# Cutting attention's exponential in four and issuing all weight loads from SyncE, in a BitNet-style attention and feed-forward layer

## The chip, the cores and the metric

The kernel runs on one Trainium2 chip, on all 8 cores. Each core computes one element of a batch of 8 by itself. The metric is the device time of the slowest core in microseconds (us). Engines are called PE (TensorE), DVE (VectorE), ACT (ScalarE), POOL (GpSimd) and SP (SyncE). DMAs are issued by SP, ACT or POOL and run on 16 DMA engines that a core's queues share.

## The reference

```python
xn = layernorm(x)                                   # x: 8 x 2048 x 2048, one 2048 x 2048 per core
# attention: 16 query heads, 4 key/value heads of 128, RoPE, causal
xqkv = quant_input(xn) @ wqkv.T                     # quant_input: rows to 8-bit integers and back
scores = where(causal, q @ k.T / sqrt(128), -inf)
out = softmax(scores) @ v
out = out * rsqrt(mean(out * out) + 1e-5) * norm_w
s = quant_input(out) @ wo.T
# feed-forward with ternary weights: round(w / mean|w|) clipped to -1, 0, 1
h = silu(bit_linear(xn, w_gate)) * bit_linear(xn, w_up)      # 2048 -> 8192
h = rms_norm(h, ln_weight)
x + s * silu(bit_linear(h, w_down))                 # 8192 -> 2048
```

## The kernel before

The program is written as a plan: `Plan.do` and `Plan.dma` append an operation to the list of one engine, with the semaphore counts that it waits for, and `emit` writes out each list in the order in which the calls were made. So each engine runs strictly in the order of the code, and an instruction that waits holds up all that its engine has behind it. A DMA is an entry in the list of the engine that issues it, and its waits are that engine's. `Plan.dma` also makes each DMA wait until the DMA that last used its semaphore has landed; SP and POOL rotate over four semaphores each, ACT over two. On DVE and ACT each instruction also waits for the engine's own previous one (line 128); where an operation asks for a drain, a drain and a no-op follow, and the no-op raises the semaphore (lines 132 and 133).

The stages, one after the other on each core:

1. Layer norm and quantization of x, transposed into `qxf` (from line 440 on), and the projection to q, k and v (line 576) with RoPE. Queries go to `qf` in HBM, keys to `kf`.
2. Attention in 4 blocks of 512 query rows (`qb`), each with 16 heads. Head h of block qb loads its queries (`tok_qf`, 128 KB, on SP, double-buffered, free again when the score matmuls of the head before last are done). Then, for each of the qb+1 groups of 4 key chunks, PE computes four score matmuls of 512 columns (line 680) into the four PSUM banks of `quad`, and ACT takes one exponential over all 2048 columns (line 688), which waits for all four matmuls and frees all four banks. After the last group DVE masks the diagonal part (line 698), PE multiplies by v (line 708), DVE normalizes (lines 716 and 719).
3. Between the heads the code calls `drive_w(7)`. It advances a generator that prepares the ternary weights, `phase_w_gen`, by seven steps. For each of the three weights (gate `wgT`, up `wuT`, down `wdT`) a summing pass of 64 pieces of 1 MB reads the weight and sums its absolute values (DVE, line 351, 2.3 us a piece), and a ternary pass of 64 pieces reads it again, makes it ternary (DVE, lines 390, 394 and 397, 4.9 us a piece) and stores it from POOL as `tg`, `tu` or `td`. Two buffers alternate; the load of a piece (`tok_d`, lines 346 and 384, issued by ACT) waits for DVE's use of the piece before the last. The three weights take 390 steps, so heads 0 to 55 of the 64 carry pieces: the gate weight up to the first heads of block 1, the up weight up to the middle of block 2, the down weight up to the middle of block 3.
4. After each block: normalization, quantization, and the output projection (line 816).
5. The feed-forward part, in 4 quarters of 512 rows. The gate/up stage has 16 blocks of 512 columns (`ob`). Each loads two halves of `tg` (1 MB each, on SP) and two of `tu` (1 MB each, on ACT) into single buffers. The gate halves wait for the last gate matmul of the block before, the up halves for its last up matmul. For each of four row tiles PE then runs 16 gate matmuls (line 908) and 16 up matmuls (line 916), half of them on each 1 MB half; ACT takes a Silu (line 928), DVE a product (line 933). Then h is normalized, quantized and transposed, and the down projection (line 1060) reads `td` in slices of 2 MB, even ones on SP, odd ones on ACT, in the two buffers that held `tg` and `tu`. At the end of a quarter x and the attention's result `sA` are loaded again on SP, combined (lines 1094 and 1097) and stored.

Of the kernel before, what the change touches and what calls it, by code (L numbers as in the profile page):

```python
# [9 lines left out]
ACT = mybir.ActivationFunctionType  # L10
# [20 lines left out]
ENGS = ("sync", "gpsimd", "tensor", "vector", "scalar")  # L31
SEM_OF = {"sync": "sd", "gpsimd": "sg", "tensor": "st", "vector": "sv", "scalar": "ss"}
DMA_SEMS = {"sync": ["da0", "da1", "da2", "da3"],
            "gpsimd": ["ga0", "ga1", "ga2", "ga3"],
            "scalar": ["ca0", "ca1"]}
ALL_SEMS = (["st", "sv", "ss", "sd", "sg"] + DMA_SEMS["sync"]
            + DMA_SEMS["gpsimd"] + DMA_SEMS["scalar"])


class Arena:  # L40
# [29 lines left out]
class Plan:  # L70
    def __init__(self, nc):
        self.nc = nc
        self.ops = {e: [] for e in ENGS}
        self.cnt = {s_: 0 for s_ in ALL_SEMS}
        self.rr = {"sync": 0, "gpsimd": 0, "scalar": 0}
        self.maxw = {e: {} for e in ENGS}

    def _waits(self, eng, waits):
# [38 lines left out]
    def emit(self, block, sems):  # L117
        def runner(eng_name):
            chain = eng_name in ("vector", "scalar")
            own = SEM_OF.get(eng_name)  # L120

            def body(e):
                prev = 0
                for (fn, waits, tok, drain, incn) in self.ops[eng_name]:
                    for (sem, val) in waits:
                        e.wait_ge(sems[sem], val)
                    if chain and prev > 0:
                        e.wait_ge(sems[own], prev)
                    inst = fn(e)
                    if tok is not None:  # L130
                        if drain:
                            e.drain()
                            e.nop().then_inc(sems[tok[0]], incn)  # L133
                        else:
                            inst.then_inc(sems[tok[0]], incn)
                        if chain and incn == 1:
                            prev = tok[1]
                    elif drain:
                        e.drain()
            return body  # L140

        block.sync(runner("sync"))
        block.gpsimd(runner("gpsimd"))
        block.tensor(runner("tensor"))
        block.vector(runner("vector"))
        block.scalar(runner("scalar"))
# [16 lines left out]
def build_program(debug=False, phases=5, p2_qbs=4, p3_qs=4):  # L163
# [37 lines left out]
    s128bc = nc.alloc_sbuf_tensor("s128bc", [128, 1], F32)  # L201
# [25 lines left out]
    AB = Arena(nc, "ab", BF16, 69632)  # L227
# [111 lines left out]
    def phase_w_gen(wT, tern_d, nrows_chunks, wide, col_mc, col_s, done_sink):  # L339
# [5 lines left out]
        wsrc = wT.rearrange("(c p) n -> c p n", p=128)  # L345
        for i in range(npieces):
            ch, pc = divmod(i, npieces_per_chunk)
            tok_d = p.dma("scalar", AF.ap(wb_off + (i % 2) * WP, WP),
                          wsrc[ch][:, pc * WP:(pc + 1) * WP],
                          waits=[red_tok[i % 2]] + (bar_w1 if i < 2 else []))  # L350
            red_tok[i % 2] = p.do("vector", lambda e, i=i: e.reduce_sum(  # L351
                wacc.ap()[:, i:i + 1], AF.ap(wb_off + (i % 2) * WP, WP),
                axis=AX.X, apply_absolute_value=True), waits=[tok_d], inc=True,
                drain=False)
            yield
# [27 lines left out]
        out_tok = [None, None]  # L383
        for i in range(npieces):
            ch, pc = divmod(i, npieces_per_chunk)
            tok_d = p.dma("scalar", AF.ap(wb2 + (i % 2) * WP, WP),
                          wsrc[ch][:, pc * WP:(pc + 1) * WP],
                          waits=[use_tok[i % 2]] + ((bar_w2 + [tv3]) if i < 2 else []))
            sap = wsc.ap()[:, col_s:col_s + 1]
# [254 lines left out]
    if phases >= 3:  # L644
# [21 lines left out]
        for qb in range(p2_qbs):  # L666
            nch = 4 * (qb + 1)
            pv_done = []
            for h in range(NH):
# [6 lines left out]
                for grp in range(qb + 1):  # L676
                    mm_toks = []
                    for cc in range(4):
                        c = grp * 4 + cc
                        tmm = p.do("tensor", lambda e, c=c, cc=cc, g=g, hh=hh: e.matmul(  # L680
                            quad_ap(cc),
                            AB.ap(kf_off + g * 2048 + c * 128, 128),
                            AB.ap(qft_off + (hh % 2) * 512, 512),
                            start=True, stop=True),
                            waits=[tok_qf, tok_kf, quad_tok[cc]], inc=True)
                        mm_toks.append(tmm)
                    qf_tok[hh % 2] = mm_toks[-1]
                    texp = p.do("scalar", lambda e, grp=grp: e.activation(  # L688
                        AB.ap(probs_off + grp * 2048, 2048), quad.ap(),
                        ACT.Exp, scale=s128bc.ap()),  # L690
                        waits=mm_toks + [probs_guard, t_s128], inc=True, drain=True)
                    exp_toks.append(texp)
                    for cc in range(4):
                        quad_tok[cc] = texp
                def _mask(e, qb=qb):
                    r = None
# [150 lines left out]
    if phases >= 4:  # L847
# [31 lines left out]
        for Q in range(p3_qs):  # L879
# [6 lines left out]
            for ob in range(NF):  # L886
                tok_g = []
                tok_u = []
                for hf in range(2):
# [4 lines left out]
                        .rearrange("(c p) n -> p c n", p=128),  # L894
                        waits=[wgt_tok[0]] + (tern_done + p2_last if Q == 0 and ob == 0 else [])))
                    tok_u.append(p.dma(
                        "scalar", AB.t.ap()[:, wu_off + hf * 8 * 512:wu_off + (hf + 1) * 8 * 512]
                        .rearrange("p (c n) -> p c n", n=512),
                        tu_d[hf * 1024:(hf + 1) * 1024, ob * 512:(ob + 1) * 512]
                        .rearrange("(c p) n -> p c n", p=128),  # L900
# [144 lines left out]
            for ob in range(4):  # L1045
                dmm_last = [None] * 4
                for sl in range(4):
                    buf = wg_off if sl % 2 == 0 else wu_off
                    tok_td = p.dma(("sync", "scalar")[sl % 2],
                                   AB.t.ap()[:, buf:buf + NF * 512]  # L1050
                                   .rearrange("p (c n) -> p c n", n=512),
                                   td_d[sl * 2048:(sl + 1) * 2048, ob * 512:(ob + 1) * 512]
# [92 lines left out]
```

## Time and profile before

| | us |
|---|---|
| median of 2 runs (9400.91 and 9442.76) | 9421.83 |
| the profiled execution: its own time | 9472.3 |
| its span, first to last instruction of the slowest core (core 3) | 9470.7 |
| spans of all cores | 9426.3 to 9470.7 |
| attention with all that lies between, roughly 1560 to 4965 of the span | 3405 |
| feed-forward part, roughly from 4965 to the end | 4505 |
| mean granted TensorE clock, as a share of 2.4 GHz | 0.727 to 0.734 |

In a row of a timeline the first number is the start in us from the start of the span, the second the length of the (merged) group; then engine, line of the kernel, operation, result and operands, how many instructions were merged, and in brackets the idle time of the engine before it with what ended that idle time. SPq and ACTq are the queues of instructions of SP and ACT; a DMA there is the issue and not the transfer.

### The profile page before, as it was taken

Reading aid. Unit: us, or ns where it says so; the run is one execution under the profiler, and the core shown is the slowest. Engines: PE = TensorE matmul, PEld = TensorE weight load, DVE = VectorE, ACT = ScalarE, POOL = GpSimd, SP = SyncE. Lnnn points to the kernel's source line nnn. Section 1 sums busy time; section 2 is a strip of 40 time slices with the busy share of each in tenths; the row PEclk is TensorE's granted clock in tenths of the full one; section 3 lists DMA queues with packets and bytes.
Section 4 is the critical chain, followed back from the end, with each engine's and each line's share of the span. In section 5 each row is a group of like instructions: output and inputs, shape, how many; then the busy total and the mean of one; then the engine's idle time right before and its main releaser. Section 6 shows DMA issues by size and latency. Waiting matters only on the chain.

```text
span 9470.7 us, 64946 instructions; the slowest of 8 cores (9426.3 to 9470.7 us)
## 1 busy us (share of the span) xinstructions
PE 4597.5 (49%) x19950; PEld 2008.8 (21%) x19950; DVE 3610.8 (38%) x5307; ACT 755.3 (8%) x722; POOL 182.8 (2%) x274
## 2 busy tenths in 40 slices
PE   1134444102211412142448846788376882968637
PEld 0011111001110111111213312333132330423213
DVE  6733333675556365636330043000620007010260
ACT  1000000000010011101200010000100001000100
POOL 0000000000000000000000000000000000000000
PEclk9987776556555655565668966799588885989858
DMA  1020003674666365446323312433034330343204
GB/s 50 34 62 18 18 18 122 222 219 99 200 220 199 84 202 203 160 112 202 91 62 107 125 45 71 146 118 119 27 106 152 107 110 15 129 138 125 80 27 151
DMA packets 562087, 1064.11 MB, mean 112 GB/s; under 512 B 17619, under 2 KB 472275, under 8 KB 506323
## 3 DMA queue, kind: packets, MB, share of 16 engines
q10 hardware_dynamic: 254464, 604.01, 19.9%
q1 hardware_dynamic: 224372, 262.47, 8.8%
q0 software_dynamic: 82912, 193.48, 7.5%
q8 instruction: 168, 2.75, 0.1%
q14 instruction: 171, 1.40, 0.1%
HBM read 963.94 MB, written 144.70 MB: 117 GB/s over the span
## 4 chain that ended last, share of the span: by engine, by line
PE 40%; DVE 26%; DMA 23%; issue 6%; ACT 3%; DVEq 1%; ACTq 1%; SPq 0%; POOL 0%; POOLq 0%
PE quad L1060 10%; PE quad L916 9%; PE quad L908 8%; DMA ab<-tu 5%; PE quad L576 5%; DVE ab L397 3%; DVE wacc L351 2%; PE quad L816 2%; DMA tu<-ab 2%; DMA tg<-ab 2%; ACT ab L688 2%; DMA ab<-tg 2%; DMA ab<-woT 2%; DMA af<-wuT 2%; DMA af<-wgT 2%
## 5 line engine op out<-in xcount | busy, mean ns | idle before, releaser
L908 PE MATMUL quad<-ab 128*128 128x512 bf16 x4096 | 1048.9, 412 | 436.7 <-DMA ab<-tg 436.5
L916 PE MATMUL quad<-ab 128*128 128x512 bf16 x4096 | 975.6, 391 | 57.5 <-DMA ab<-tu 56.5
L933 DVE SCALAR_TENSOR_TENSOR ab<-quad,c_au,ab 128x512 bf16<-128x512 f32 x256 | 192.2, 751 | 2114.8 <-PE quad L916 2114.8
L1060 PE MATMUL quad<-ab 128*128 128x512 bf16 x4096 | 921.7, 390 | 2.7 <-DVEq L1041 2.7
L680 PE MATMUL quad<-ab 128*128 128x512 bf16 x640 | 262.2, 554 | 1186.0 <-ACTq L133 1172.4
L908 PEld LDWEIGHTS quad<-ab 128*128 128x128 bf16 x4096 | 415.0, 103 | 1034.0 <-issue 696.5
L688 ACT ACTIVATE ab<-quad,s128bc 128x2048 bf16<-128x2048 f32 x160 | 314.7, 1967 | 3610.1 <-PE quad L680 1767.5
L351 DVE TENSOR_REDUCE wacc<-af 128x1 f32<-128x2048 f32 x192 | 438.9, 2286 | 313.6 <-DMA af<-wuT 107.2
L576 PE MATMUL quad<-ab 128*128 128x512 bf16 x1536 | 474.5, 479 | 162.8 <-DMA ab<-wqkvT 162.8
L916 PEld LDWEIGHTS quad<-ab 128*128 128x128 bf16 x4096 | 404.7, 100 | 597.3 <-issue 227.0
L708 PE MATMUL pva<-ab 128*128 128x129 bf16 x1280 | 150.3, 298 | 780.8 <-DVE ab L698 771.0
L1060 PEld LDWEIGHTS quad<-ab 128*128 128x128 bf16 x4096 | 409.1, 100 | 514.0 <-issue 108.5
L1023 PE MATMUL tra<-identb,ab 128*128 128x128 bf16 x512 | 135.6, 265 | 782.9 <-DVE ab L1014 683.5
L397 DVE SCALAR_TENSOR_TENSOR ab<-ab 128x2048 bf16<-128x2048 bf16 x192 | 440.1, 2292 | 20.1
L1094 DVE TENSOR_TENSOR ab<-ab 128x2048 bf16<-128x2048 bf16 x16 | 19.6, 1225 | 1056.5 <-ACTq L133 927.0
L390 DVE TENSOR_SCALAR ab<-af,wsc 128x2048 bf16<-128x2048 f32 x192 | 247.1, 1287 | 288.5 <-DMA tu<-ab 97.1
L928 ACT ACTIVATE ab<-quad,c_ag 128x512 bf16<-128x512 f32 x256 | 175.9, 687 | 2232.0 <-PE quad L908 1876.6
L680 PEld LDWEIGHTS quad<-ab 128*128 128x128 bf16 x640 | 69.3, 123 | 1327.5 <-issue 1318.4
L816 PE MATMUL quad<-ab 128*128 128x512 bf16 x1024 | 266.2, 426 | 140.8 <-DMA ab<-woT 140.8
L708 PEld LDWEIGHTS pva<-ab 128*128 128x128 bf16 x1280 | 123.5, 137 | 844.6 <-issue 844.6
L576 PEld LDWEIGHTS quad<-ab 128*128 128x128 bf16 x1536 | 179.3, 119 | 423.4 <-issue 335.0
L592 DVE TENSOR_SCALAR af<-quad,c_ax 128x512 f32<-128x512 f32 x80 | 60.1, 751 | 513.9 <-PE quad L576 513.9
(174 smaller groups left out, 3606.3 us busy)
## 6 DMA issues: line engine op xcount, KB each, us to landing
af<-wgT ACTq DMA_DIRECT2D x128, 1024.0 KB, 5.9
af<-wuT ACTq DMA_DIRECT2D x128, 1024.0 KB, 6.3
af<-wdT ACTq DMA_DIRECT2D x128, 1024.0 KB, 6.4
ab<-tu ACTq DMA_DIRECT2D x128, 1024.0 KB, 9.9
ab<-tg SPq DMA_DIRECT2D x128, 1024.0 KB, 8.7
ab<-td SPq DMA_DIRECT2D x32, 2048.0 KB, 8.1
ab<-td ACTq DMA_DIRECT2D x32, 2048.0 KB, 8.2
af<-x SPq DMA_DIRECT2D x32, 1024.0 KB, 6.5
```

The lines of the kernel that those rows point to most:

```text
L351: red_tok[i % 2] = p.do("vector", lambda e, i=i: e.reduce_sum(wacc.ap()[:, i:i + 1], AF.ap(wb_off + (i % 2) * WP, WP), axis=AX.X, apply_ab ...
L390: p.do("vector", lambda e, i=i, sap=sap: e.tensor_scalar(AB.ap(t1o, WP), AF.ap(wb2 + (i % 2) * WP, WP), sap, 0.5, ALU.mult, ALU.is_ge), wa ...
L397: use_tok[i % 2] = tvq = p.do("vector", lambda e, i=i: e.scalar_tensor_tensor(AB.ap(too + (i % 2) * WP, WP), AB.ap(t1o, WP), -1.0, AB.ap(t ...
L576: tm = p.do("tensor", lambda e, f=f, ti=ti, m=m, qi=qi: e.matmul(quad_ap(qi), qxf_ap(f, ti * 128, 128), AB.ap(wkb_off + (m % 2) * NF * 512 ...
L680: tmm = p.do("tensor", lambda e, c=c, cc=cc, g=g, hh=hh: e.matmul(quad_ap(cc), AB.ap(kf_off + g * 2048 + c * 128, 128), AB.ap(qft_off + (h ...
L688: texp = p.do("scalar", lambda e, grp=grp: e.activation(AB.ap(probs_off + grp * 2048, 2048), quad.ap(), ACT.Exp, scale=s128bc.ap()), waits ...
L708: tmm = p.do("tensor", lambda e, c=c, j=j, g=g, pvp=pvp, nch=nch: e.matmul(pvp.ap()[:, 0:129], AB.ap(probs_off + c * 512 + j * 128, 128), ...
L816: tmm = p.do("tensor", lambda e, f=f, j=j, ob=ob, qi=qi: e.matmul(quad_ap(qi), AB.ap(qof_off + j * 2048 + f * 128, 128), AB.ap(wo_off + f ...
L908: tg_mm = p.do("tensor", lambda e, f=f, ti=ti, gi=gi: e.matmul(quad_ap(gi), AB.ap(qxq_off + f * 512 + ti * 128, 128), AB.ap(wg_off + f * 5 ...
L916: tu_mm = p.do("tensor", lambda e, f=f, ti=ti, ui=ui: e.matmul(quad_ap(ui), AB.ap(qxq_off + f * 512 + ti * 128, 128), AB.ap(wu_off + f * 5 ...
L933: e.scalar_tensor_tensor(AB.ap(hq_off + ti * DI + ob * 512, 512), quad_ap(ui), st_au.ap()[:, tt:tt + 1], sg, ALU.mult, ALU.mult),
L1060: "tensor", lambda e, f=f, ti=ti, fg=fg, buf=buf: e.matmul(quad_ap(ti), AB.ap(hq_off + ti * DI + fg * 128, 128), AB.ap(buf + f * 512, 512) ...
```

## The change

It has two parts.

The exponential over 2048 columns becomes four of 512 columns, one for each PSUM bank. Each waits only for its own score matmul, and frees its own bank. The mask still waits for the last of them.

All loads that ACT issued are issued by SP: the weight pieces of both passes, the up halves in the gate/up stage, and the odd slices of the down projection. ACT then issues no DMA, its two DMA semaphores go, and the condition in `emit` that kept DMAs out of ACT's own chain goes with them. The calls stay where they are in the code, so the loads now stand in SP's list between the loads that SP had before.

```diff
@@ Plan.emit @@
-                        if chain and incn == 1:
+                        if chain:
                             prev = tok[1]
@@ phase_w_gen, summing pass; the ternary pass is changed alike @@
-            tok_d = p.dma("scalar", AF.ap(wb_off + (i % 2) * WP, WP),
+            tok_d = p.dma("sync", AF.ap(wb_off + (i % 2) * WP, WP),
                           wsrc[ch][:, pc * WP:(pc + 1) * WP],
                           waits=[red_tok[i % 2]] + (bar_w1 if i < 2 else []))
@@ attention @@
-                    texp = p.do("scalar", lambda e, grp=grp: e.activation(
-                        AB.ap(probs_off + grp * 2048, 2048), quad.ap(),
-                        ACT.Exp, scale=s128bc.ap()),
-                        waits=mm_toks + [probs_guard, t_s128], inc=True, drain=True)
-                    exp_toks.append(texp)
                     for cc in range(4):
+                        texp = p.do("scalar", lambda e, grp=grp, cc=cc: e.activation(
+                            AB.ap(probs_off + grp * 2048 + cc * 512, 512),
+                            quad.ap()[:, cc * 512:(cc + 1) * 512],
+                            ACT.Exp, scale=s128bc.ap()),
+                            waits=[mm_toks[cc], probs_guard, t_s128],
+                            inc=True, drain=True)
+                        exp_toks.append(texp)
                         quad_tok[cc] = texp
@@ gate/up stage @@
                     tok_u.append(p.dma(
-                        "scalar", AB.t.ap()[:, wu_off + hf * 8 * 512:wu_off + (hf + 1) * 8 * 512]
+                        "sync", AB.t.ap()[:, wu_off + hf * 8 * 512:wu_off + (hf + 1) * 8 * 512]
@@ down projection @@
-                    tok_td = p.dma(("sync", "scalar")[sl % 2],
+                    tok_td = p.dma("sync",
```

In the rows of the order below, a row is one instruction (or some alike, with x), with what it waits for in brackets: `st`, `sv` and `ss` are the semaphores of PE, DVE and ACT, `da0` to `da3` those of SP's DMAs, `ca0` and `ca1` those of ACT's. `wgT` is a weight piece, `qf` the queries of a head.

ACT in block 0 of attention, before: the pieces of one head stand between its exponential and the next head's.

```order
L688 ACTIVATE ab<-quad,s128bc 128x2048 [waits st,ss]
L133 NO_OP
L113 DMA af<-wgT 128x2048 [waits sv,ca1,ss]
L113 DMA af<-wgT 128x2048 [waits sv,ca0,ss]
L113 DMA af<-wgT 128x2048 [waits sv,ca1,ss]
L113 DMA af<-wgT 128x2048 [waits sv,ca0,ss]
L113 DMA af<-wgT 128x2048 [waits sv,ca1,ss]
L113 DMA af<-wgT 128x2048 [waits sv,ca0,ss]
L113 DMA af<-wgT 128x2048 [waits sv,ca1,ss]
L688 ACTIVATE ab<-quad,s128bc 128x2048 [waits st,ss]
```

SP at the same place had nothing but query loads before; now the pieces stand between two of them.

```order
L111 DMA ab<-qf 128x512 [waits da1]
L111 DMA af<-wgT 128x2048 [waits sv,da2]
L111 DMA af<-wgT 128x2048 [waits sv,da3]
L111 DMA af<-wgT 128x2048 [waits sv,da0]
L111 DMA af<-wgT 128x2048 [waits sv,da1]
L111 DMA af<-wgT 128x2048 [waits sv,da2]
L111 DMA af<-wgT 128x2048 [waits sv,da3]
L111 DMA af<-wgT 128x2048 [waits sv,da0]
L111 DMA ab<-qf 128x512 [waits da1]
```

The next head's query load moved from a list of its own to a place behind all seven pieces, and ACT's list now holds only exponentials there.

SP in the gate/up stage, before: the two halves of `tg` for a block, the first of which waits for PE. ACT had the two halves of `tu`.

```order
L113 DMA ab<-tg 128x8x512 [waits st,da2]
L113 DMA ab<-tg 128x8x512 [waits da3]
L113 DMA ab<-tg 128x8x512 [waits st,da0]
L113 DMA ab<-tg 128x8x512 [waits da1]
```

SP at this place now, two blocks.

```order
L111 DMA ab<-tg 128x8x512 [waits st,da2]
L111 DMA ab<-tu 128x8x512 [waits st,da3]
L111 DMA ab<-tg 128x8x512 [waits da0]
L111 DMA ab<-tu 128x8x512 [waits da1]
L111 DMA ab<-tg 128x8x512 [waits st,da2]
L111 DMA ab<-tu 128x8x512 [waits st,da3]
L111 DMA ab<-tg 128x8x512 [waits da0]
L111 DMA ab<-tu 128x8x512 [waits da1]
```

The second half of `tg` moved behind the first half of `tu`, which has a wait for PE of its own.

## Rows read from the trace of the kernel before

**Rows 1.** The page's busy time by engine, with the share of the span.

```profile
PE 4597.5 (49%) x19950; PEld 2008.8 (21%) x19950; DVE 3610.8 (38%) x5307; ACT 755.3 (8%) x722; POOL 182.8 (2%) x274
```

**Rows 2.** List of waits: engine, line, waited for, us in total, times, longest.

```profile
PE quad L680 <- ACTq L133: 1172.4, 96, 38.0
```

**Rows 3.** Timeline of a head of block 0 in the summing pass.

```profile
1689.32 27.24 ACTq L113 DMA_DIRECT2D af<-wgT  x7
...
1716.88 1.97 ACT L688 ACTIVATE ab<-quad,s128bc 128x2048 bf16<-128x2048 f32 x1 [29.04 <-DVE wacc L351]
...
1721.69 2.29 DVE L351 TENSOR_REDUCE wacc<-af 128x1 f32<-128x2048 f32 x1 [1.19 <-DMA af<-wgT]
1724.09 1.43 DVE L698 TENSOR_TENSOR ab<-ab,maskb 128x512 bf16<-128x512 bf16 x4
```

**Rows 4.** Timeline of a head of block 2 in the summing pass.

```profile
3596.31 3.57 ACTq L113 DMA_DIRECT2D af<-wdT  x2
...
3605.93 2.29 DVE L351 TENSOR_REDUCE wacc<-af 128x1 f32<-128x2048 f32 x1 [1.97 <-DMA af<-wdT]
...
3608.59 1.97 ACT L688 ACTIVATE ab<-quad,s128bc 128x2048 bf16<-128x2048 f32 x1 [2.23 <-PE quad L680]
3610.79 1.43 DVE L698 TENSOR_TENSOR ab<-ab,maskb 128x512 bf16<-128x512 bf16 x4 [2.57 <-ACTq L133]
```

**Rows 5.** Timeline: last exponential and mask, block 1 summing, block 2 ternary.

```profile
2645.96 1.97 ACT L688 ACTIVATE ab<-quad,s128bc 128x2048 bf16<-128x2048 f32 x1 [2.23 <-PE quad L680]
...
2648.50 1.43 DVE L698 TENSOR_TENSOR ab<-ab,maskb 128x512 bf16<-128x512 bf16 x4
...
3315.99 1.97 ACT L688 ACTIVATE ab<-quad,s128bc 128x2048 bf16<-128x2048 f32 x1 [2.23 <-PE quad L680]
...
3320.34 0.76 DVE L698 TENSOR_TENSOR ab<-ab,maskb 128x512 bf16<-128x512 bf16 x2
```

**Rows 6.** Waits of DVE, stretches 3560 to 3918 and 4140 to 4585 us.

```profile
DVE ab L698 <- ACTq L133: 22.5, 9, 2.8
...
DVE ab L698 <- ACTq L133: 35.3, 8, 15.4
```

**Rows 7.** Timeline: start of a gate/up block with TensorE's clock partly lowered.

```profile
5172.81 78.22 SPq L113 DMA_DIRECT2D ab<-tg  x6
...
5177.07 1.00 ACTq L113 DMA_DIRECT2D ab<-tu  x2
...
5179.23 2.26 PE L908 MATMUL quad<-ab 128*128 128x512 bf16 x8 [2.36 <-DMA ab<-tg]
5182.37 2.26 PE L908 MATMUL quad<-ab 128*128 128x512 bf16 x8 [0.88 <-DMA ab<-tg]
...
5185.25 2.26 PE L916 MATMUL quad<-ab 128*128 128x512 bf16 x8 [0.62 <-DMA ab<-tu]
5188.05 2.26 PE L916 MATMUL quad<-ab 128*128 128x512 bf16 x8 [0.54 <-DMA ab<-tu]
```

**Rows 8.** The page's DMA issues: KB each, median us from issue to landing.

```profile
ab<-qf SPq DMA_DIRECT2D x64, 128.0 KB, 3.2
```

**Rows 9.** Timeline of ACT: a Silu of 512 columns, two squares in a row.

```profile
5526.21 0.69 ACT L928 ACTIVATE ab<-quad,c_ag 128x512 bf16<-128x512 f32 x1 [6.22 <-PE quad L908]
...
5534.51 3.62 ACT L954 ACTIVATE sqscr<-ab 128x4096 bf16<-128x4096 bf16 x1 [0.20 <-ACTq L133]
```

**Rows 10.** Timeline: start of a gate/up block at full clock.

```profile
5284.65 0.98 SPq L113 DMA_DIRECT2D ab<-tg  x2
...
5288.16 1.03 ACTq L113 DMA_DIRECT2D ab<-tu  x2
...
5290.97 3.36 PE L908 MATMUL quad<-ab 128*128 128x512 bf16 x8 [3.01 <-DMA ab<-tg]
...
5299.78 1.89 PE L916 MATMUL quad<-ab 128*128 128x512 bf16 x8 [0.91 <-DMA ab<-tu]
```

**Rows 11.** The page's costliest groups: busy, mean ns, idle before, releaser.

```profile
L1060 PE MATMUL quad<-ab 128*128 128x512 bf16 x4096 | 921.7, 390 | 2.7 <-DVEq L1041 2.7
```

More of the change, by code:

```diff
@@ L33 @@
 DMA_SEMS = {"sync": ["da0", "da1", "da2", "da3"],
[L34 to L37, printed above, removed]
+            "gpsimd": ["ga0", "ga1", "ga2", "ga3"]}
+ALL_SEMS = ["st", "sv", "ss", "sd", "sg"] + DMA_SEMS["sync"] + DMA_SEMS["gpsimd"]
 class Arena:
@@ L74, in __init__ @@
         self.cnt = {s_: 0 for s_ in ALL_SEMS}
-        self.rr = {"sync": 0, "gpsimd": 0, "scalar": 0}
+        self.rr = {"sync": 0, "gpsimd": 0}
         self.maxw = {e: {} for e in ENGS}
@@ L385, in phase_w_gen @@
             ch, pc = divmod(i, npieces_per_chunk)
-            tok_d = p.dma("scalar", AF.ap(wb2 + (i % 2) * WP, WP),
+            tok_d = p.dma("sync", AF.ap(wb2 + (i % 2) * WP, WP),
                           wsrc[ch][:, pc * WP:(pc + 1) * WP],
```

## The prediction, made before the changed kernel ran

> **What bounds the kernel now.** I read the page's busy shares first, then the list of waits, then the timeline of single heads and single weight blocks, because no engine is busy for even half of the span: PE 49%, DVE 38%, ACT 8% [rows 1]. So the time lies in round trips, and a change of order is worth what it does to them. The list of waits names the largest that matters here: PE's score matmuls wait 1172 us in all for ACT's exponentials [rows 2].
>
> In attention, DVE sets the pace of a head: it works through seven weight pieces, and the next head's mask is queued behind them. Blocks are query blocks of 512 rows, from 0 to 3. Take a head of block 0 (one group of four key chunks) [rows 3]. ACT issues the head's seventh piece, called W7 here, until E = 1689.32+27.24 = 1716.56. Only then comes the next head's exponential, 1716.88 to 1718.85. Piece W7 is reduced from 1721.69, after a DMA wait, and the mask starts at 1724.09. The exponential is ready 5.2 us before the mask wants it: that is its cover. In block 1 the last exponential ends at 2647.93 and the mask starts at 2648.50, a cover of about 0.5 us; in block 2's ternary pass it ends at 3317.96 and the mask starts at 3320.34, 2.3 us [rows 5]. In block 2's summing pass there is none: E = 3599.88, three exponentials 4.19 us apart, the last starts at 3608.59, and DVE idles 2.57 us before the mask [rows 4]. The masks of that stretch wait 22.5 us over 9 heads, those of block 3 (with pieces) 35.3 us over 8, one of them 15.4 [rows 6].
>
> In the feed-forward part PE is the bound, and each of the 64 gate/up blocks begins with a stall on DMA: the gate halves are asked for at 5172.81, the up halves at 5177.07 when PE finishes the old up matmuls, and PE starts its four half groups of 8 matmuls at 5179.23, 5182.37, 5185.25 and 5188.05 [rows 7]. So the first 1 MB takes 6.4 us from issue, and each further one lands 2.8 to 3.1 us after the one before, whichever queue it came from.
>
> **The change, part by part.**
>
> *Weight pieces move from ACT to SP.* The loads themselves are issued under the same conditions (the DVE instruction that frees the buffer), so the pieces come no earlier. What changes is what stands behind them. Before, it was the next head's exponential; the `qf` load of 128 KB ran on an idle SP a whole head ahead. Now `qf` of head h+1 is SP's next entry after W7 of head h. It is issued right after E, its data is behind W7's 1 MB, PE cannot begin the scores until it lands, and ACT waits for PE. W7 is on DVE 5.1 us after E in rows 3 and 6.05 us after E (3605.93) in rows 4. I take 5.3, nearer to the first (my choice), and 0.4 for the extra eighth of a megabyte at 2.9 us per MB: `qf` lands at E+5.7. The bounds: E+3.3, if it lands as when alone (3.2 us [rows 8]) and passes W7, and E+7.2, if it lands like a second large load, some 1.5 us later than I take.
>
> The Trainium skill, page "DMA: Bandwidth & Descriptors", section "Queues, rings and completion order", says that each DMA engine takes a ring's descriptors in ring order, and round-robins between the rows of different issuers. This trace agrees where two loads share SP: the second gate half, issued 0.45 us after the first, comes 3.1 us later. By that rule the E+3.3 bound would be out of reach.
>
> *The exponential is cut in four.* One of 512 columns takes 0.69 us, as the Silu of the same shape does [rows 9], and the next one follows after the drain, the no-op and a semaphore in 0.20 us, as between the two squares of L951 and L954 [rows 9]: 0.89 us per chunk, 3.56 per group, against 4.19 before. The first one starts after one score matmul instead of four: the four with their semaphores fill 4.19-1.97 = 2.2 us, so I put one at 0.7. ACT stays the slower side, so PE's next matmul into a freed bank is hidden.
>
> *Sum per head.* With n groups, the last exponential ended at E+2.3+4.19(n-1) before: 2.3, 6.5, 10.7, 14.9. After, it ends at E+5.7+0.7+3.56n-0.2: 9.8, 13.3, 16.9, 20.4. It is later by 7.5, 6.8, 6.2 and 5.5 us, less the cover:
> - 9 heads of block 0 in the summing pass: 7.5-5.2 = 2.3 each, 21 us.
> - the ternary heads of block 0 and most of block 1: DVE works 4.9 us on a piece instead of 2.3, and two pieces stand behind W7's issue, so the cover is some 5.2 us more than in the summing pass: 10.4 in block 0, which hides all, and 5.7 in block 1, where 1.1 us sticks out, 7 us over six heads.
> - 9 heads of block 1 in the summing pass: 6.3 each, 57 us.
> - 5 ternary heads of block 2: 3.9 each, 19 us; 10 summing heads: about 6.0, 60 us.
> - 8 heads of block 3 with pieces: 5.5 each, 44 us.
> - The last 7 heads and the first of each block have no pieces ahead of `qf`. There only the split acts: a gain of 0.63 us per group where PE is at 2.4 GHz, none where ACT was already back to back; I put it at nothing.
>
> That is 208 us; I take 210. By the lower bound of `qf` each is 2.4 us less: 107 us. By the upper one, 1.5 more on some 43 heads: 275 us.
>
> *Up halves move from ACT to SP.* The order of issue becomes gate 0, up 0, gate 1, up 1, where up 0 waits for the last up matmul. Before, both gate halves were asked for while PE still ran the 16 old up matmuls. Now gate 1 stands behind up 0's wait. In rows 7: gate 0 at 5172.81 lands as before. Up 0 at 5177.07 lands 6.4 us later at 5183.5, gate 1 at 5186.4, up 1 at 5189.3. PE has done gate 0's 8 matmuls at 5181.5 and stalls to 5186.4. Three half groups of 2.26 us follow without a stall and end at 5193.2, where they ended at 5188.05+2.26 = 5190.3: 2.9 us lost. In the block at full clock [rows 10] the old up matmuls take 3.5 us: up 0 lands at 5288.16+6.3 = 5294.5, gate 1 at 5297.4, three half groups of 1.89 end at 5303.1, against 5299.78+1.89 = 5301.7: 1.4 us. With a quarter of 60 blocks of the first kind that is 60 x (0.25x2.9+0.75x1.4) = 107 us.
>
> There is a second part. Right after the stall, 8 matmuls took 3.36 us instead of 1.89 [rows 10]: nearly twice as long, as at 1.2 GHz in place of 2.4. Now that slow stretch mostly falls into a wait for the next megabyte and costs nothing. With a second stall of about 5 us, followed by three half groups that nothing hides, such a stretch costs 1.5 us. If it comes each time it is 90 us; I take half, 45. Together 150 us. Bounds: 50 (no second slow stretch, and PE, which rests more, is at 2.4 GHz in the blocks that now run below it), and 275 (1.5 us each time, and all blocks like rows 7).
>
> *The rest.* The first block of each of the four quarters gets gate 1 one megabyte later: 2 to 3 us each, 10 us. The down-projection's loads alternate between buffers and each waits for matmuls 17 us or more ahead of its use; in one queue they keep that order, and PE's wait there is now 2.7 us in all [rows 11]: nothing. The reload of `x` and `sA` is now behind one more down load, still a whole slice early: nothing. An issue costs SP 0.33 us, hidden.
>
> The sum is 210+150+10 = 370 us over the profiled execution: 9472+370 = 9842. That execution stood 50.5 us above the median of the runs, 9421.8, so the forecast for the median is 9421.8+370, about 9790 us, 3.9% slower.
>
> **Rivals.**
> - *Not slower: the exponential is set free.* ACT no longer holds the exponential behind seven DMA issues. If the scores were ready, it would run in mid-head, and DVE's waits at the masks would go: 22.5 and 35.3-15.4, 42 us. The feed-forward part would stay. That gives 9380. It decides by one point: whether `qf` of the next head is landed before W7 is issued. SP's order says that it isn't issued before.
> - *Same within 2%: the late transfers find cover.* `qf` overlaps W7 and lands at E+3.3, 107 us; gate 1 comes early enough that only its first stall is moved, and the clock that PE gains by resting pays for it, some 10 us: 9540. Speaking for it: all queues end on the same 16 DMA engines. Against it: rows 7, where the fourth megabyte lands 15 us after the first issue, in whatever order.
> - *Much slower.* The second slow stretch comes in each block, and blocks cost like rows 7 plus 1.5 us: 275, with `qf` at its upper bound 275 and 10: 9980.
>
> The Trainium skill, same page, section "Issuing engines are not separate DMA queues", says that issuing from several engines only saves the sequencer's time to issue. By it alone the 544 moved loads cost SP 0.33 us each, all hidden, and only the split of the exponential would act: no slower than before. The trace agrees as to the bandwidth (the same spacing across queues, rows 7), but has nothing on what stands behind a waiting entry.
>
> **How the numbers follow.** Forecast 0.76 (its own range 9680 to 9880), much slower 0.12, cover 0.09, set free 0.03. The range takes in part of the cover case and of the much slower one: 9600 to 9930. Two per cent, 188 us, is about what a measurement of this kernel tells from no change. Faster by more than that: no case reaches it, 0.02 for what I don't see. Within it: both cover cases, 0.10. Slower: 0.88.
>
> **What would show it.** In the changed kernel's trace PE's score matmuls should wait for the load of `qf` some 5 to 6 us in each of about 45 heads, and DVE should wait for ACT before the masks of blocks 1 to 3 about 6 us a head. ACT's exponentials should be 640 of 0.69 us, 0.20 us apart. In the feed-forward part `tg` should hold PE twice per block, the second time about 5 us, and `tu` hardly at all. Scores that start well before W7 lands, or a second `tg` wait under 2 us, would prove me wrong.

## The result, and the profile after

The changed kernel took 9916.72 us (median of 11 runs, 9886.89 to 9943.33), beside 9435.09 us for the kernel before in the same comparisons: a ratio of 1.0511, with a 95% interval of 1.0487 to 1.0535. That is some 480 us, or 5.1%, slower. The forecast was 370 us slower: the direction and the whole range (9600 to 9930) held, and the size was short by nearly a quarter. The time lies above the 9680 to 9880 that the forecast case gave itself, and nearer to the 9980 of the rival "much slower" than to the 9790 of the forecast.

The page of the profile after has these lines for those of [rows 1] and for the groups that the prediction speaks of. In the changed code L678 is the score matmul and L687 the exponential; the mask is still L698 and the gate matmul L908.

```profile
PE 4691.7 (47%) x19950; PEld 2029.3 (20%) x19950; DVE 3610.2 (36%) x5307; ACT 880.5 (9%) x1202; POOL 181.1 (2%) x274
...
L908 PE MATMUL quad<-ab 128*128 128x512 bf16 x4096 | 1101.3, 426 | 613.7 <-DMA ab<-tg 613.7
L678 PE MATMUL quad<-ab 128*128 128x512 bf16 x640 | 318.2, 568 | 1849.5 <-DMA ab<-qf 1712.3
...
L687 ACT ACTIVATE ab<-quad,s128bc 128x512 bf16<-128x512 f32 x640 | 439.9, 687 | 3820.3 <-PE quad L678 3665.2
...
L698 DVE TENSOR_TENSOR ab<-ab,maskb 128x512 bf16<-128x512 bf16 x256 | 91.6, 420 | 466.4 <-ACTq L131 465.8
```

Before, the gate matmuls and the mask had these lines (page, list of waits).

```profile
L908 PE MATMUL quad<-ab 128*128 128x512 bf16 x4096 | 1048.9, 412 | 436.7 <-DMA ab<-tg 436.5
```

```profile
DVE ab L698 <- ACTq L133: 190.0, 28, 15.4
```

DVE does the same work (3610 us), so the added time is waiting. PE's score matmuls, which waited for ACT in [rows 2], now wait for the load of `qf`. Most of those 1712 us cost nothing, since PE has nothing else to do while DVE works on the pieces. The part that costs shows at the mask: DVE waits there 466 us for ACT, where it waited 190 before. The gate matmuls wait 614 us for `tg`, where they waited 437.

A head of block 2 in the summing pass, the counterpart of [rows 4], reads like this.

```profile
3758.72 15.36 SPq L111 DMA_DIRECT2D af<-wdT  x5
...
3774.18 0.38 SPq L111 DMA_DIRECT2D ab<-qf  x1
...
3778.83 2.29 DVE L349 TENSOR_REDUCE wacc<-af 128x1 f32<-128x2048 f32 x1 [2.10 <-DMA af<-wdT]
3779.12 2.29 PE L678 MATMUL quad<-ab 128*128 128x512 bf16 x5 [23.71 <-DMA ab<-qf]
3779.86 0.69 ACT L687 ACTIVATE ab<-quad,s128bc 128x512 bf16<-128x512 f32 x1 [31.25 <-PE quad L678]
3780.80 0.69 ACT L687 ACTIVATE ab<-quad,s128bc 128x512 bf16<-128x512 f32 x1 [0.26 <-ACTq L131]
```

W7's issue ends at E = 3774.08, `qf` is issued next, and PE starts the scores 0.3 us after DVE starts W7's sum: E+5.0. The exponentials then follow 0.95 us apart, with a gap of 0.26 us and not the 0.20 of [rows 9].

A gate/up block, the counterpart of [rows 7] and [rows 10].

```profile
5809.13 0.36 SPq L111 DMA_DIRECT2D ab<-tg  x1
...
5812.59 0.36 SPq L111 DMA_DIRECT2D ab<-tu  x1
...
5813.04 0.53 SPq L111 DMA_DIRECT2D ab<-tg  x1
5813.67 1.52 SPq L111 DMA_DIRECT2D ab<-tu  x1
5814.93 3.02 PE L908 MATMUL quad<-ab 128*128 128x512 bf16 x8 [2.49 <-DMA ab<-tg]
5822.35 3.56 PE L908 MATMUL quad<-ab 128*128 128x512 bf16 x8 [4.41 <-DMA ab<-tg]
5825.72 3.65 PE L916 MATMUL quad<-ab 128*128 128x512 bf16 x16
```

The second gate half is issued 3.9 us after the first, when the up half ahead of it has had its wait. PE stalls twice, 2.5 and 4.4 us, and not at all for `tu`. The 8 matmuls after the second stall take 3.56 us, where 1.89 is full speed. The profile's row for that stretch (busy time of PE, PEld, DVE, ACT and POOL, then granted clock, DMA share, GB/s) gives a granted clock of 0.52, so nearly all of it ran at 1.2 GHz; in the 7.1 us behind it the clock is 1.00.

```profile
5822.35:5825.90 3.55, 3.54 (x9) 1.27 (x10) 0.00 (x0) 0.00 (x0) 0.00 (x0) 0.52 0.32 102
```

To see where the time came from, I took the distance from mask to mask per head, and DVE's idle time within it, from the instruction records (means over cores 1, 3, 5 and 7, in us):

| heads | before | after | changed by | idle before masks, before and after |
|---|---|---|---|---|
| block 0, summing | 32.7 | 34.2 | +1.5 | 0, 2.6 |
| block 0, ternary | 51.2 | 52.8 | +1.6 | 0, 0 |
| block 1, summing | 33.2 | 38.8 | +5.6 | 0, 6.5 |
| block 1, ternary | 53.1 | 55.7 | +2.6 | 0, 2.4 |
| block 2, ternary | 53.4 | 60.1 | +6.7 | 0, 6.3 |
| block 2, summing | 37.0 | 43.8 | +6.9 | 2.9, 10.2 |
| block 3, ternary | 56.0 | 65.6 | +9.6 | 2.3, 10.2 |
| block 3, without pieces | 22.8 | 23.8 | +1.0 | 14.3, 14.9 |

From the first mask of a block to its last, the four blocks of attention grew by 25, 68, 103 and 84 us (means of cores 0, 3, 5 and 7), 280 us in all. The gate/up stage grew by some 45 us a quarter (mean of the cores), 180 us in all: from the end of the old up matmuls to the end of the first row tile a block takes 16.9 us, where it took 13.8 (core 3).

### The profile page after: what moved, and what is told of

It is laid out like the page before. It is cut to its first block, busy times and chain, and to the rows that moved or that the text cites. A ratio compares the mean times of both kernels' runs of the same rounds, so it can differ in the third digit from the quotient of the medians.

```text
span 9914.5 us, 66786 instructions; the slowest of 8 cores (9824.5 to 9914.5 us)
## 1 busy us (share of the span) xinstructions
PE 4691.7 (47%) x19950; PEld 2029.3 (20%) x19950; DVE 3610.2 (36%) x5307; ACT 880.5 (9%) x1202; POOL 181.1 (2%) x274
## 4 chain that ended last, share of the span: by engine, by line
PE 40%; DVE 24%; DMA 21%; issue 7%; ACT 5%; DVEq 1%; SPq 1%; ACTq 1%; POOL 0%; POOLq 0%
PE quad L916 9%; PE quad L1060 9%; PE quad L908 9%; DMA ab<-tg 6%; PE quad L574 5%; ACT ab L687 4%; DMA ab<-qf 3%; PE quad L816 3%; DVE ab L395 2%; DMA tg<-ab 2%; DVE wacc L349 2%; DMA ab<-woT 2%; DMA ab<-wqkvT 2%; DMA tu<-ab 2%; PE pva L708 1%
## 5 line engine op out<-in xcount | busy, mean ns | idle before, releaser
L908 PE MATMUL quad<-ab 128*128 128x512 bf16 x4096 | 1101.3, 426 | 613.7 <-DMA ab<-tg 613.7
L678 PE MATMUL quad<-ab 128*128 128x512 bf16 x640 | 318.2, 568 | 1849.5 <-DMA ab<-qf 1712.3
L916 PE MATMUL quad<-ab 128*128 128x512 bf16 x4096 | 957.5, 388 | 0.0
L1060 PE MATMUL quad<-ab 128*128 128x512 bf16 x4096 | 893.6, 382 | 2.7 <-DVEq L1041 2.7
L687 ACT ACTIVATE ab<-quad,s128bc 128x512 bf16<-128x512 f32 x640 | 439.9, 687 | 3820.3 <-PE quad L678 3665.2
L908 PEld LDWEIGHTS quad<-ab 128*128 128x128 bf16 x4096 | 421.5, 105 | 1236.6 <-issue 858.0
L574 PE MATMUL quad<-ab 128*128 128x512 bf16 x1536 | 473.2, 478 | 167.1 <-DMA ab<-wqkvT 167.1
L678 PEld LDWEIGHTS quad<-ab 128*128 128x128 bf16 x640 | 66.8, 111 | 2077.0 <-issue 2074.6
L388 DVE TENSOR_SCALAR ab<-af,wsc 128x2048 bf16<-128x2048 f32 x192 | 246.9, 1286 | 304.8 <-DMA tu<-ab 97.8
L816 PE MATMUL quad<-ab 128*128 128x512 bf16 x1024 | 291.5, 456 | 139.1 <-DMA ab<-woT 139.1
L698 DVE TENSOR_TENSOR ab<-ab,maskb 128x512 bf16<-128x512 bf16 x256 | 91.6, 420 | 466.4 <-ACTq L131 465.8
L392 DVE TENSOR_SCALAR ab<-af,wsc 128x2048 bf16<-128x2048 f32 x192 | 246.9, 1286 | 20.7
```

The source lines that it names most:

```text
L388: p.do("vector", lambda e, i=i, sap=sap: e.tensor_scalar(AB.ap(t1o, WP), AF.ap(wb2 + (i % 2) * WP, WP), sap, 0.5, ALU.mult, ALU.is_ge), wa ...
L392: p.do("vector", lambda e, i=i, sap=sap: e.tensor_scalar(AB.ap(t2o, WP), AF.ap(wb2 + (i % 2) * WP, WP), sap, -0.5, ALU.mult, ALU.is_gt), i ...
L574: tm = p.do("tensor", lambda e, f=f, ti=ti, m=m, qi=qi: e.matmul(quad_ap(qi), qxf_ap(f, ti * 128, 128), AB.ap(wkb_off + (m % 2) * NF * 512 ...
L687: texp = p.do("scalar", lambda e, grp=grp, cc=cc: e.activation(AB.ap(probs_off + grp * 2048 + cc * 512, 512), quad.ap()[:, cc * 512:(cc + ...
L816: tmm = p.do("tensor", lambda e, f=f, j=j, ob=ob, qi=qi: e.matmul(quad_ap(qi), AB.ap(qof_off + j * 2048 + f * 128, 128), AB.ap(wo_off + f ...
L908: tg_mm = p.do("tensor", lambda e, f=f, ti=ti, gi=gi: e.matmul(quad_ap(gi), AB.ap(qxq_off + f * 512 + ti * 128, 128), AB.ap(wg_off + f * 5 ...
```

## The experiments

Ratios are to the kernel before, run on the same chip, with 95% intervals. "SP order" is my account: the new places in SP's list cost the time.

**One part of the change at a time.** The first four kernels are the one before with one edit each.

```diff
 split_only:  the exponential in four, as in the change; all loads stay
 pieces_only: p.dma("scalar", AF.ap(...)) -> p.dma("sync", AF.ap(...))   (both passes)
 up_only:     tok_u.append(p.dma("scalar", ...)) -> p.dma("sync", ...)
 down_only:   p.dma(("sync", "scalar")[sl % 2], ...) -> p.dma("sync", ...)
```

> The kernel before with only the exponential cut in four; all loads stay where they were. Theory A (my account: the order in SP's queue is the cost, and the split is nearly neutral): the scores are ready long before ACT is free, so the last exponential ends at E+0.33+0.95*4n-0.26 against E+2.3+4.19(n-1): 1.6, 1.2, 0.8 and 0.4 us later for n = 1 to 4, hidden in block 0 and small elsewhere, and about 0.9 us per head in the 8 heads without pieces. Sum 20 to 35 us: ratio 1.002 to 1.004. Theory B (the split is the cost: four times the fixed part of an ACTIVATE plus drain and semaphore, 480 added instructions): at least a third of the 480 us: ratio 1.015 or more.

> The kernel before with only the 384 weight-piece loads moved to SP; the exponential stays whole. Theory A (qf behind the seventh piece): the last exponential ends at E+5.0+2.1+0.1+1.97+4.19(n-1), that is E+9.2, 13.4, 17.5, 21.7, as late as with the split; the four attention blocks grow by 260 to 290 us in all: ratio 1.027 to 1.031. The gate/up stage is unchanged. Theory C (the shared DMA engines interleave the queues, so the issuing engine only matters for issue time): ratio 1.000 to 1.005.

> The kernel before with only the 128 loads of tu moved to SP. Theory A (the second gate half waits behind the first up half, which waits for PE): each of some 60 blocks grows by about 3.0 us, from 13.8 to 16.9 us between the end of the old up matmuls and the end of the first row tile; 160 to 190 us: ratio 1.017 to 1.020; attention unchanged. Theory C (only the issue time counts): 1.000.

> The kernel before with only the 32 odd slices of td moved to SP. All theories of mine: no PE wait in the down projection and no change at the quarter ends beyond 5 us: ratio 0.999 to 1.001. If the reload of x and sA, now behind one more 2 MB slice, sticks out at the ends of the quarters, 4 x 10 us: ratio 1.004.

| kernel | median us | ratio | interval |
|---|---|---|---|
| split_only | 9470.52 | 1.0050 | 1.0015 to 1.0084 |
| pieces_only | 9700.23 | 1.0286 | 1.0239 to 1.0332 |
| up_only | 9629.07 | 1.0195 | 1.0149 to 1.0241 |
| down_only | 9431.15 | 0.9997 | 0.9966 to 1.0028 |

The pieces cost 2.9%, the up halves 2.0%, the split 0.5%, the down slices nothing. The three costs add up to 5.3% where the whole change costs 5.1%. Theories B and C fall. In the trace of pieces_only the score matmuls wait for `qf` as in the changed kernel; in that of up_only only `tg` holds PE for longer. First pieces_only, then up_only, from their lists of waits:

```profile
PE quad L680 <- DMA ab<-qf: 1720.5, 54, 45.1
DVE ab L698 <- ACTq L133: 473.7, 58, 15.3
```

```profile
PE quad L908 <- DMA ab<-tg: 629.6, 128, 63.3
```

Only the split was dearer than the 20 to 35 us that I expected of it, though its interval reaches down to 14 us; there is more on it below.

**The changed kernel with the order mended.** Every load stays on SP.

```diff
 qf_first, in the loop over heads (and once for head 0 ahead of it):
+                load_qf(hh + 1)          # the load of the next head's queries
                 drive_w(7)
 gate_first:
                 for hf in range(2):
                     tok_g.append(p.dma("sync", ...))
+                for hf in range(2):
                     tok_u.append(p.dma("sync", ...))
 both_first:  the two together
 queues_only: the changed kernel with the exponential whole again
```

> The changed kernel, with the query load of head h+1 placed in SP's list ahead of head h's seven pieces. Theory A (position in SP's list is the whole attention cost): the scores are ready early, ACT is free, so the exponentials of the next head run while DVE works on the pieces, and DVE's waits at the masks vanish for all heads with pieces. Attention falls back to a little below the kernel before (minus 42 us at the masks, plus 7 to 10 us in the heads without pieces), the gate/up loss of 170 stays: ratio to the kernel before 1.012 to 1.017. Theory D (one queue for all loads is slower by itself, or the split is the cost): stays above 1.03.

> The changed kernel, with both gate halves of a block in SP's list ahead of both up halves. Theory A: the second tg wait of 4.2 us per block shrinks to about 0.8 as before, blocks fall back by 3.0 us, attention stays slow: ratio 1.030 to 1.034. Theory D (SP's single queue is slower by itself): stays at 1.045 or more.

> The changed kernel with both orders mended; every load is still issued by SP and the exponential is still in four. Theory A: both losses go and the masks wait less than in the kernel before: ratio 0.994 to 0.999. Theory D: above 1.01.

> The changed kernel with the exponential whole again (all loads on SP). Theory A: as pieces_only and up_only together, 430 to 480 us: ratio 1.046 to 1.051; within 25 us of the changed kernel. Theory B (the split is a third of the loss): ratio 1.035 or less.

| kernel | median us | ratio | interval |
|---|---|---|---|
| qf_first | 9616.06 | 1.0193 | 1.0168 to 1.0217 |
| gate_first | 9696.56 | 1.0281 | 1.0257 to 1.0305 |
| both_first | 9398.43 | 0.9958 | 0.9944 to 0.9973 |
| queues_only | 9899.08 | 1.0484 | 1.0448 to 1.0520 |

Moving two entries in SP's list takes the whole loss back, with one queue for all loads and the exponential in four: theory D falls. qf_first and gate_first came out just outside what I had written, one above (1.0193 against 1.012 to 1.017) and one below (1.0281 against 1.030 to 1.034): with one order mended, the cost of the other part alone is left, that of up_only (1.0195) and that of pieces_only (1.0286). What qf_first saves at the masks against the kernel before (152 us of waits, not 190) doesn't show in its time; the costs of the split, of which more below, are of the same size. queues_only is what pieces_only and up_only give together. In the list of waits of gate_first, `tg` and `tu` hold PE for 514 us together, where it was 493 before the change (437 and 57).

```profile
PE quad L909 <- DMA ab<-tg: 403.3, 90, 59.1
...
PE quad L917 <- DMA ab<-tu: 110.7, 123, 1.3
```

In both_first the waits of the masks are those that no order can hide, the first head of each block and the seven heads without pieces.

```profile
DVE ab L707 <- ACTq L131: 151.3, 11, 15.4
```

That is 38 us below the 190 of the kernel before, about the 42 us that my first rival had promised to a kernel in which the scores are ready when ACT is free.

**Is it the place in the queue, or the moment?** The forecast had `qf` land late because its data stand behind W7's in SP's ring. This kernel asks for `qf` in the same moment, but on ACT's queue.

```diff
-                tok_qf = p.dma("sync", AB.ap(qft_off + ...), ...,
-                               waits=[qf_tok[hh % 2]] + p1_last)
+                tok_qf = p.dma("scalar", AB.ap(qft_off + ...), ...,
+                               waits=[qf_tok[hh % 2]] + p1_last + [w_wait[0]])  # what W7 waited for
```

> The changed kernel, with the query load issued by ACT at the same moment as before, that is when the DVE instruction that releases the seventh piece is done, but in ACT's own queue beside that piece instead of behind it. It tells the queue order apart from the moment of issue. Theory E (the data stand behind the 1 MB of the piece because they share a ring; another ring is served in turn): qf lands about 3.5 us after the piece's issue instead of 5.2 to 6.5, masks wait 2 to 2.5 us less per head, some 80 to 110 us in all: ratio 1.036 to 1.041. Theory F (the DMA engines are full with the piece anyway, or only the moment of issue counts): qf lands with or just before the piece, ratio 1.047 to 1.051.

It came to 9935.93 us, ratio 1.0544 (1.0500 to 1.0588, from 2 runs): no faster than the changed kernel, and a little above what theory F had written (1.047 to 1.051). A head of block 0; the first of the three pieces is W7:

```profile
1743.02 9.71 SPq L113 DMA_DIRECT2D af<-wgT  x3
1743.08 0.34 ACTq L113 DMA_DIRECT2D ab<-qf  x1
...
1749.97 2.29 DVE L353 TENSOR_REDUCE wacc<-af 128x1 f32<-128x2048 f32 x1 [4.43 <-DMA af<-wgT]
1750.14 1.86 PE L683 MATMUL quad<-ab 128*128 128x512 bf16 x4 [27.01 <-DMA ab<-qf]
```

Issued in the same moment from an empty queue of its own, the 128 KB come with the 1 MB piece, 7 us later. Over the eight cores the median from issue to landing of `qf` is 2.9 to 3.7 us before the change, 5.2 to 6.3 behind the piece, and 5.8 to 6.9 beside it. So theory E's time falls: another queue, asked at the same moment, doesn't help.

The trace's records of single DMA transfers show why. W7 moves as 128 transfers of 8 KB, `qf` as 128 of 1 KB. In the changed kernel the first transfer of `qf` starts when on average 120 of W7's 128 have started: the order in the ring is kept, as forecast. In qf_act_with_w7 it starts after 27 of them, and from there the two go side by side: a quarter, half and three quarters of W7's transfers have started 2.8, 3.6 and 4.4 us after its issue, the same shares of `qf` at 3.5, 4.3 and 5.0, and the last of `qf` 0.4 us after the last of W7 (means of 100 heads in the summing passes, cores 1, 3, 5 and 7). So the two queues are served in turn, but by number of transfers and not by bytes, and a load with as many transfers as its neighbour ends with it. In the kernel before, `qf` was mostly asked for when the last piece had landed. Where it wasn't, that trace has the delay too: on core 3 two query loads issued on SP's own queue 0.1 and 1.3 us after a piece of ACT's took 7.8 and 7.0 us to land.

**The rest of the split.** In split_only DVE waited 0.33 us more per head for the value matmuls. In the code the first value matmul of a head gets one wait for each exponential of the last group, so four after the split and one before it.

```diff
-                            waits=[tmask, pv_tok[j % 2]] + exp_toks if c == 0 else (),
+                            waits=[tmask, pv_tok[j % 2], exp_toks[-1]] if c == 0 else (),
```

> The kernel before with the exponential in four, and the first value matmul of a head waiting only for the last exponential, as one wait, instead of the last four. In split_only DVE waited 0.33 us more per head for the value matmuls than in the kernel before (1.54 against 1.21 in block 0). Theory G (three more semaphore waits on PE's sequencer, about 0.1 us each): this goes back to 1.21. Theory H (the drain and no-op of the split, or the clock): it stays at 1.54.

This kernel ran once, 9442.94 us beside a median of 9424.33 (9407.87 to 9438.69), so its time shows no gain; the trace does. DVE's wait for the first value matmul, first in split_only, then in split_one_wait:

```profile
DVE o_inv L718 <- PE pva L710: 162.1, 126, 2.7
```

```profile
DVE o_inv L718 <- PE pva L710: 136.5, 126, 2.3
```

It is back at the 136.2 us of the kernel before: theory G holds, since the drains and no-ops of the split are all still there. Three more waits on exponentials that had ended before the mask cost 0.33 us (1.54 against 1.21 per head in block 0), some 0.1 us each.

**Two versions that go further.**

```diff
 both_whole: both_first with the exponential whole
 half_free:  both_first, and
-                        waits=[wgt_tok[0]] + ...
+                        waits=[wgt_tok[1 - hf]] + ...      # the token of the half's own last 8 matmuls
```

> The changed kernel with both orders mended (as both_first) and the exponential whole again. If the split costs what split_only showed (extra waits 0.33 us a head, 0.7 us a head without pieces), this is 20 to 45 us faster than both_first: ratio 0.990 to 0.994. If the split pays once ACT is free, it is slower than both_first: 0.998 or more.

> As both_first, and each half of the gate and up buffers is released when its own last 8 matmuls are done, not the other half's: the first gate half is asked for 1.9 us earlier in each block, the first up half too. Theory A (a block's start hangs on the landing of the first gate half and then on one megabyte per 2.9 us): PE starts and ends the first row tile about 1.5 to 1.9 us earlier in 60 blocks, 90 to 115 us: ratio 0.984 to 0.987. If the bandwidth or the falling clock gives it back: 0.992 or more.

both_whole took 9374.21 us, 0.9948 (0.9927 to 0.9968); half_free 9371.65 us, 0.9944 (0.9924 to 0.9964). Both beat the kernel before by half a per cent, and neither is told apart from both_first by these intervals. both_whole lies just outside what I had written (0.990 to 0.994); half_free misses its first case (0.984 to 0.987) and falls in the second (0.992 or more). So what the split costs once the order is mended is not shown by these times. In half_free the first row tile of a block ends 12.8 us after the old up matmuls, where both_first has 13.8 (core 3): 1 us a block and not 1.5 to 1.9.

```profile
6500.25 2.08 SPq L111 DMA_DIRECT2D ab<-tg  x2
...
6503.71 3.12 SPq L111 DMA_DIRECT2D ab<-tu  x2
...
6507.21 1.89 PE L919 MATMUL quad<-ab 128*128 128x512 bf16 x8 [1.91 <-DMA ab<-tg]
6510.07 1.89 PE L919 MATMUL quad<-ab 128*128 128x512 bf16 x8 [0.98 <-DMA ab<-tg]
...
6513.17 1.89 PE L929 MATMUL quad<-ab 128*128 128x512 bf16 x8 [1.22 <-DMA ab<-tu]
```

The first half is asked for earlier but takes 7.0 us from its issue, against 6.3 in [rows 10]. From its first gate matmul to its last up matmul the gate/up stage took 532 to 536 us a quarter on this core, and 547 to 551 in both_first, 59 us less in all. Most of that doesn't show in the time of the profiled execution (9384.2 us against 9401.3), because of the part that the edit doesn't touch: all that runs ahead of the first gate matmul took 5011 us on this core against 4960 in both_first. Within half_free alone that part ranges from 4947 to 5011 us over the cores, so this is scatter and not a cost of the edit. The two versions together were not tried.

## Why the prediction was right, and where it was short

*The size.* In the sum, attention was to cost 210 us and the feed-forward part 160; the profiled executions show 280 and some 180.

*The pieces ahead of `qf`.* The mechanism was right, shown by pieces_only and qf_first. In the summing passes the times agree: in the head of block 2 above, the last chunk ends at 3779.86+11x0.95+0.69 = 3791.0, E+16.9, as forecast. That it agrees to a tenth is luck: the scores started 0.7 us earlier than I took, and the longer gaps between 12 exponentials took 0.7 us back. Heads grew by 1.5 (forecast 2.3), 5.6 (6.3) and 6.9 (6.0 to 6.2) us. The ring was the right reason for the delay (120 of W7's 128 transfers start ahead of it), and not the whole of it: from a queue of its own, asked for in the same moment, `qf` landed no earlier. (The lower bound of 107 us for this part adds up to 104; nothing hangs on it.)

*The ternary heads were mis-sized.* Block 2 grew by 6.7 us a head and not 3.9, block 3 by 9.6 and not 5.5, block 1 by 2.6 and not 1.1, block 0 by 1.6 and not 0. The term that was too small is the landing of `qf`: from E to PE's first score matmul it is 5.0 to 5.7 us in the summing passes and 7.1 to 8.1 in the ternary ones (means by block, cores 1, 3, 5 and 7), where I took 5.7, read from heads of the summing pass, for all. The trace before already had the difference: there pieces landed 5.6 to 6.0 us after issue in the summing passes and 6.6 to 6.9 in the ternary ones (medians by weight, the same cores). That POOL's store of a piece is issued together with W7 and `qf` in the ternary pass is a likely cause that no run tests. A head of block 3, from the timeline of the changed kernel (core 5):

```profile
4436.92 7.39 SPq L111 DMA_DIRECT2D af<-wdT  x2
...
4444.45 0.47 SPq L111 DMA_DIRECT2D ab<-qf  x1
...
4451.68 2.29 PE L678 MATMUL quad<-ab 128*128 128x512 bf16 x5 [39.97 <-DMA ab<-qf]
...
4452.41 0.69 ACT L687 ACTIVATE ab<-quad,s128bc 128x512 bf16<-128x512 f32 x1 [48.29 <-PE quad L678]
```

E is 4444.31, and PE starts at E+7.4, where I had taken 5.7 for all passes and 7.2 as the far end. The last exponential ends at E+23.0 (4452.41+15x0.95 and 0.69), where I had 20.4: 1.7 us of it from the landing and 16 gaps of 0.06 us, 0.9. Besides, DVE waits in block 3 0.3 us more a head for the value matmuls and some 1.1 us more for the landing of stores (0.1 on core 5, 1.6 on core 3). In block 0 these two, 0.3 and 1.3 us, are all of the growth, since its masks still wait for nothing. The cause of the longer waits for stores was not tried.

*The split at nothing.* It cost 47 us by the ratio of split_only, which is uncertain by two thirds of itself. What the traces show of it: 0.33 us a head for 64 heads from the three added waits, 21 us, and in each of the seven heads without pieces 1.0 us more in all (22.8 to 23.8). That is less than 30 us; what makes up the rest, if it isn't the uncertainty, is open. In those heads ACT was to be "already back to back"; the gap of 0.26 us makes 16 chunks of 0.95 us, 15.2, against 14.9 us that scores and whole exponentials took. The two squares of [rows 9] wait for ACT alone, the exponential for PE as well, which is a likely reason for the 0.06 us between the gaps.

*The up halves.* Forecast 150 us, and 10 for the first blocks of the quarters; measured 184 by up_only (0.0195 of 9438). The stall on gate 1 was 4.2 us on average against the 4.9 of the working, and the slow stretch after it, which I had counted in half the blocks, came in nearly all: the 8 matmuls took 3.5 us on average (core 3) against 1.89 at full clock. 60 x (1.78+1.5) = 197 would have been the sum with all of them.

*The rivals.* "Much slower" was the nearest in time, and half of its conditions came: the slow stretch in nearly each block, and `qf` at its upper bound or past it, though only in the ternary passes. What did not come is that all blocks cost as [rows 7]. "Set free" was a wrong account of the changed kernel, and right on what a kernel with the order mended saves at the masks (39 us in both_first, 42 forecast). The cover case fell with the landings of `qf` and `tg`. What the Trainium skill says on the page "DMA: Bandwidth & Descriptors", section "Issuing engines are not separate DMA queues", that issuing from several engines only saves the sequencer's time to issue, holds here for the 32 down slices and not for the 384 pieces and 128 up halves: what it leaves out is what stands behind a waiting entry. The Trainium skill's section "Queues, rings and completion order" of that page has each DMA engine round-robin between the rows, a packet at a time. In qf_act_with_w7 the transfers of the two queues do go side by side, after the first 27 of W7; but that doesn't bring `qf` home ahead of the piece, as theory E had expected, when both have the same number of transfers.

## What to carry to other kernels

A DMA queue filled by one engine is a list in program order, and an entry that waits holds up every later one. Before moving loads to another engine, write out the new list and look for a load that is needed early behind one that is released late; here, moving two entries was worth 5.5%, and with them moved, one queue for all loads did no harm (0.9958). Issuing the needed load from another queue in the same moment is no cure. Hand a consumer the last token of a chain only, and cut an instruction in pieces only where the overlap is worth more than the gap and the waits that each piece adds.

## What I had not expected of the hardware

A 128 KB load from an empty queue of its own landed no earlier than one behind a 1 MB load issued in the same moment (medians of 5.8 to 6.9 and 5.2 to 6.3 us over the cores). In the kernel before, where it was mostly asked for when the last piece had landed, the medians are 2.9 to 3.7 us, and 2.1 to 2.2 us is what it took in the last heads, beside no piece at all. Between two queues the 128 transfers of 1 KB and the 128 of 8 KB advanced side by side.

Waits on semaphores that were fulfilled long ago cost PE about 0.1 us each, which was 0.33 us a head.

After a stall of 4.2 us on average, PE's next 8 matmuls ran at about half the speed (3.5 us against 1.89) in 57 of 60 gate/up blocks of core 3, with a granted clock of 0.51. A stall thus costs more than its length, as long as nothing else is waited for behind it.
